# Graph attention and gated graph steps on one core: reciprocals, node-row scaling and the tail of the attention moved in program order

## What was changed

In ScalarE's program `gains` is cut into three parts: tiles 0 to 2 at the end of turn 1's first work, tiles 3 to 6 in turn 2 ahead of the edge columns, tiles 7 to 9 behind the excesses of block 1. The upper half of block 1 is evacuated in turn 1 instead of at the start of turn 2. `counts_out` also waits for the excesses of the block before. In VectorE's program `reciprocals(J - 2)` at the end of turn J becomes `reciprocals(J - 3)` behind the first one-hots of turn J, one turn later, and the last of them stands behind `gate_biases`. In the tail VectorE's `weigh(9)` goes ahead of `reciprocals(8)`, and `first_back(0)` ahead of `reciprocals(9)`; TensorE's `aggregate(9)` goes ahead of the hidden gates of chunk 1; ScalarE takes `first_gates(0)` and `attention_in(1)` earlier and `excesses(9)` later.

```diff
--- before.py
+++ after.py
@@ -553,6 +553,8 @@
                 act.wait_ge(K.countT, n + 1)
                 if later(n):
                     act.wait_ge(K.probs, n)
+                    if isinstance(n, int):
+                        act.wait_ge(K.excess, n)
                 a.activation(count[:], smallf[:, 0:NP], ACT.Copy, accum_out=total).then_inc(K.counted, 1)
 
             def excesses(n):
@@ -600,18 +602,23 @@
                 act.wait_ge(E1.w_T, 1)
                 a.copy(wT[:, W_EDGE:NWT], psD.rearrange("p (t o) -> p t o", o=P)).then_inc(E1.w_sb, 1)
 
-            def gains():
-                a.activation(s_gain[:], s_up[:], ACT.Exp).then_inc(S0.s_gain, 1)
-                act.wait_ge(S0.s_gain, 1)
-                for i in range(NT):
+            def gains(tiles):
+                if tiles[0] == 0:
+                    a.activation(s_gain[:], s_up[:], ACT.Exp).then_inc(S0.s_gain, 1)
+                    act.wait_ge(S0.s_gain, 1)
+                for i in tiles:
                     last = a.activation(Wh[:, i], Wh[:, i], ACT.Copy, scale=s_gain[:, i:i + 1])
-                last.then_inc(S0.gained, 1)
+                if tiles[-1] == NT - 1:
+                    last.then_inc(S0.gained, 1)
+
+            def upper_half(J):
+                evac(J, 1)
+                if 2 * J + 5 < NW:
+                    window_cells(2 * J + 5)
 
             def turn(J):
-                if there(J - 1):
-                    evac(J - 1, 1)
-                    if 2 * J + 3 < NW:
-                        window_cells(2 * J + 3)
+                if there(J - 1) and J != 2:
+                    upper_half(J - 1)
                 if J == 1:
                     score_row()
                 if there(J - 3):
@@ -623,13 +630,16 @@
                 if J == 1:
                     falls()
                     edge_sides()
+                    gains(range(0, 3))
+                    upper_half(1)
                 if J == 2:
+                    gains(range(3, 7))
                     edge_columns()
                 if there(J - 1):
                     counts_out(J - 1, count_sum[:, J - 1:J])
                     excesses(J - 1)
-                if J == 1:
-                    gains()
+                if J == 2:
+                    gains(range(7, NT))
 
             def falls():
                 act.wait_ge(S0.s_fall, 1)
@@ -744,13 +754,13 @@
             attn_out(NT - 3, NT - 3)
             attention_in(0, 0)
             counts_out(NT - 1, count_sum[:, NT - 1:NT])
+            first_gates(0)
             attn_out(NT - 2, NT - 2)
-            first_gates(0)
-            excesses(NT - 1)
+            attention_in(1, 1)
             first_new(0)
-            attention_in(1, 1)
             attn_out(NT - 1, NT - 1)
             first_gates(1)
+            excesses(NT - 1)
             attention_in(2, 2)
             first_new(1)
             second_norm(0, 0)
@@ -1021,8 +1031,8 @@
             def turn(J):
                 if there(J):
                     one_hots(2 * J, ranges[J][0])
-                if J == 3:
-                    reciprocals(0)
+                if there(J - 3):
+                    reciprocals(J - 3)
                 if there(J - 1):
                     read_digits(J - 1)
                 if J == 1:
@@ -1034,8 +1044,6 @@
                     one_hots(2 * J + 1, ranges[J][1])
                 if there(J + 1):
                     ranges[J + 1] = tile_ranges(dve, J + 1)
-                if J >= 3:
-                    reciprocals(J - 2)
 
             def peaks():
                 dve.wait_ge(S0.s_rows, 1)
@@ -1051,6 +1059,7 @@
             for J in range(NT):
                 turn(J)
             gate_biases()
+            reciprocals(NT - 3)
 
 
             def totals():
@@ -1173,11 +1182,11 @@
 
             read_digits(NT - 1)
             weigh(NT - 2)
+            weigh(NT - 1)
             reciprocals(NT - 2)
-            weigh(NT - 1)
             first_front(0)
+            first_back(0)
             reciprocals(NT - 1)
-            first_back(0)
             layer_sum(0, 0)
             variances(0, 0)
             totals()
@@ -1671,9 +1680,9 @@
             aggregate(NT - 2)
             gates_x(0, 0, 0, 0, 0)
             residual(1, 4)
+            aggregate(NT - 1)
             cell_free(0)
             gates_h(0, 1, 1, 1)
-            aggregate(NT - 1)
             gates_x(0, 1, 1, 1, 1)
             nodes_turn(0, 0)
             pe.wait_ge(X.sum, 1)
```

## The program it belongs to

```python
N, E, D, ALPHA = 1250, 20000, 128, 0.2
# first layer: attention over the edges, then one GRU cell
Wh = h @ W.T + b_W
e = leaky_relu((Wh @ a_src)[src] + (Wh @ a_dst)[dst] + a_b[0], ALPHA)
m = segment_max(e, dst)
ex = exp(e - m[dst])
denom = segment_sum(ex, dst)
attn = ex / where(denom > 0, denom, 1.0)[dst]
h_prime = segment_sum(attn[:, None] * Wh[src], dst) + h @ res_W.T + res_b
x = x + gru(h_prime, h)
# second layer: layernorm and relu, then four steps of typed messages
h = relu(layernorm(x))
for _ in range(4):
    trans = einsum('nd,tod->tno', h, W_edge) + b_edge[:, None, :]
    a = segment_sum(trans[argmax(edge_attr, 1), src], dst)
    h = gru(a, h)
out = x + h
```

## Baseline

| | |
|---|---|
| median of 3 runs | 425.48 us (425.25 to 427.06) |
| the profiled execution | 426.4 us, span 424.4 us |
| mean granted TensorE clock | 0.974 |
| busy | PE 367.2 us, PEld 247.0, DVE 265.5, ACT 150.5, POOL 100.6 |
| chain that ended last | PE 69%, DVE 18%, issue 5%, ACT 4% |

### Its profile

One profiled execution on the slowest core, in us unless ns is written; L12 is line 12 of the kernel. 1 busy time (PEld: TensorE's weight loads), 2 busy tenths in 40 slices (PEclk: granted clock), 3 DMA queues, 4 the chain that ended last, 5 costly groups with the idle time before them and its releaser, 6 DMA issues.

```text
span 424.4 us, 6625 instructions
## 1 busy us (share of the span) xinstructions
PE 367.2 (87%) x2057; PEld 247.0 (58%) x2057; DVE 265.5 (63%) x797; ACT 150.5 (35%) x333; POOL 100.6 (24%) x139
## 2 busy tenths in 40 slices
PE   1479758878798978888999999999999999999993
PEld 0457434656555866533557574756746575747792
DVE  6899958899989548686274544444443545434144
ACT  3354565444454535533122231322322232213021
POOL 3101100000000001010477400777003774007300
PEclk9999987999989989999999999999999999999997
DMA  5200000000000000112224201133202242012200
GB/s 146 73 1 2 0 2 1 2 1 2 2 1 2 0 2 0 49 51 102 73 53 151 81 34 74 45 105 100 87 2 93 58 148 87 26 74 52 56 14 23
DMA packets 14498, 19.88 MB, mean 47 GB/s; under 512 B 2591, under 2 KB 7728, under 8 KB 14460
## 3 DMA queue, kind: packets, MB, share of 16 engines
q1 hardware_dynamic: 10276, 12.90, 8.6%
q0 software_dynamic: 2912, 5.97, 5.7%
q10 hardware_dynamic: 1272, 0.54, 0.5%
HBM read 8.27 MB, written 11.13 MB: 46 GB/s over the span
## 4 chain that ended last, share of the span: by engine, by line
PE 69%; DVE 18%; issue 5%; ACT 4%; DVEq 2%; POOL 1%; DMA 0%; SPq 0%; ACTq 0%; POOLq 0%
PE small L1626 28%; PE big L1608 7%; PE small L1505 6%; PE big L1468 6%; DVE scores L986 3%; DVE cell_hot L967 3%; PE small L1482 3%; PE small L1647 2%; PE small L1660 2%; PE big L1571 1%; DVEq L967 1%; PE small L1571 1%; PE small L1562 1%; PE small L1573 1%; DVE digit_words L1137 1%
## 5 line engine op out<-in xcount | busy, mean ns | idle before, releaser
L1626 PE MATMUL small<-nibbles,store 128*128 128x384 fp8e4 (+1 forms) x640 | 125.8, 353 | 1.6 <-DVE store L1141 0.8
L482 POOL DMA_INDIRECT scores<-messages,w_gat x91 | 87.9, 966 | 120.5 <-DMA messages<-store 94.0
L1626 PEld LDWEIGHTS small<-nibbles,store 128*128 128x128 f16 x640 | 62.3, 98 | 64.6 <-issue 7.5
L967 DVE TENSOR_SCALAR cell_hot<-iota,cell_w,fields 128x320 bf16<-128x320 f16 x231 | 64.9, 358 | 0.9 <-issue 0.3
L1468 PE MATMUL big<-cell_hot,store 128*128 128x320 bf16 x231 | 44.8, 331 | 15.2 <-DVE cell_hot L967 12.9
L740 ACT CAST store<-digit_words 128x512 f16<-128x512 f32 x40 | 24.6, 618 | 81.6 <-DVE digit_words L1137 81.6
L1137 DVE TENSOR_TENSOR digit_words<-big,edge_rows 128x512 f32<-128x512 f32 x40 | 27.4, 690 | 40.0 <-PE big L1608 40.0
L1468 PEld LDWEIGHTS big<-cell_hot,store 128*128 x231 | 31.6, 145 | 26.1 <-issue 23.3
L1608 PE MATMUL big<-wT,h 128*128 128x512 f32 x80 | 38.6, 599 | 2.3 <-ACT h L736 2.3
L468 POOL TENSOR_TENSOR rstd<-var_e,power 128x2 f32<-128x2 f32 x5 | 3.5, 694 | 135.8 <-DVE var_e L1125 135.8
L1080 DVE SCALAR_TENSOR_TENSOR cell_hot<-rz,cell_hot 128x256 f32<-128x256 f32 (+2 forms) x29 | 11.0, 380 | 36.1 <-ACT cell_hot L711 36.1
(11 more groups left out here) (262 smaller groups left out, 489.5 us busy)
## 6 DMA issues: line engine op xcount, KB each, us to landing
messages<-store SPq DMA_DIRECT2D x40, 256.0 KB, 2.0
scores<-messages,w_gat POOLq DMA_INDIRECT x91, 2.6
xn<-in_x SPq DMA_DIRECT2D x1, 576.0 KB
out<-xn SPq DMA_DIRECT2D x4, 128.0 KB
store<-in_edge_attr SPq DMA_DIRECT2D x1, 256.0 KB
wn<-in_L_gnn_W_edge SPq DMA_DIRECT2D x1, 256.0 KB, 6.3
wn<-in_L_gnn_Wi ACTq DMA_DIRECT2D x1, 192.0 KB, 3.8
wn<-in_L_gnn_Wh_g ACTq DMA_DIRECT2D x1, 192.0 KB, 6.0
```

The costliest lines, as they stand in the source:

```text
L482: g.indirect_dma_start(out=rows16[:, u].rearrange("p a f -> p (a f)"), out_offset=None, in_=table_rows[s % 2][:], in_offset=bass.IndirectO ...
L967: last = v.tensor_scalar(half_hot[:, (before + q) % RING], iota[:, b * HALF:(b + 1) * HALF], cell_w[:, j % CELL_SETS, bass.ds(tile, 1)], f ...
L1626: last = mm(bank[:, 0:w], m16[s % 2][:, i, t, part], A8[:, t % 2, i, lo:lo + w, t // 2], start=(i == 0 and part == 0 and t == 0), stop=(i ...
```

## A guess before measuring

VectorE was taken to pace the attention, so time saved there reaches the end unless another engine becomes last. Terms 5.5 + 2.2 + 1.5 = 9.2 us off 425.5 gave 416.3; predicted 416.6 us, range 413.8 to 419.5.

## Measured

New time over old: 0.9776, so faster.

| | before | after |
|---|---|---|
| median | 426.06 us (4 runs, 425.25 to 427.06) | 416.63 us (4 runs, 415.33 to 417.00) |
| ratio | | 0.9776, 95% interval 0.9759 to 0.9793 |
| profiled span | 424.4 us | 415.0 us |
| busy PE, DVE, ACT | 367.2, 265.5, 150.5 us | 364.1, 265.3, 150.9 us |

What follows compares the result with a forecast made beforehand.

Steps and rivals of the forecast that it cites:

- First gap: Block 1's digits: VectorE idles 5.18 us while ScalarE scales node rows; evacuating the upper half earlier was to gain 5.5 us.
- Reciprocals: Ends of turns: VectorE's 3.2 us of waits for aggregations vanish, block 9's share partly replaced; 2.2 us gain.
- Tail: After weigh(9): last aggregation starts at about 150.5 instead of 153.51, less gates and late excesses; 1.5 us gain.
- The counter-argument: Features and gathers after 160 us: denser TensorE work lowers the clock, ten microseconds more, about 427 us; slower chance 0.02.

## Review

### Why the prediction was right, and where one term hid two others

The change moved work in the attention of a kernel that took 426.06 us, and 416.6 us were predicted for it, a little above the 416.3 us of its own sum; it took 416.63 us (ratio 0.9776, 0.9759 to 0.9793). The main cause of the gain is that ScalarE now evacuates the upper half of block 1 before it scales the node rows: the part with this evacuation and the split scaling, alone, took 419.44 us against 425.75, ratio 0.9868, so 5.6 of some 9.5 us.

- **First gap, 5.5 us predicted.** The step was that VectorE waits 5.18 us for the digits of block 1, which ScalarE could have evacuated in its own idle time. Right: in the traces the stretch from block 0's digits to block 2's fell from 29.77 to 24.16 us, 5.6 us. With the evacuation alone moved and the ten scalings left in one piece the kernel took 420.61 us, ratio 0.9900; so 4.3 us are the evacuation's place, and by the traces about 1.1 us are the three parts, which put 1.2 us of ScalarE's work into its idle time ahead of the counts. The 0.9 us that the last three scalings were to cost ahead of the first aggregation is there (0.97 us before edge_rows), and TensorE's next count ran at full clock, as forecast (2.34 us instead of 4.10).
- **Reciprocals, 2.2 us predicted.** The step was that VectorE's waits for the aggregations vanish, except part of block 9's. Alone this took 423.74 us, ratio 0.9949, so 2.2 us (1.1 to 3.2). After the full change the waits had fallen from 3.2 us to 0.4, and in block 9 0.97 us of waiting for the last evacuation stood where 0.23 had been. In the traces of before and after the blocks gained 3.07 us. What goes beyond the forecast is a piece that it did not see: behind the digits of block 6 VectorE had waited 1.22 us because TensorE's count ran at a low clock (granted 0.59 from 116 to 120 us, 3.66 us instead of 2.34). In a kernel with the old reciprocals whose count kept the clock that wait was 0.41 us and the block 0.80 us shorter, so 2.3 us are the reciprocals' own, as the step said. Moving the reciprocals halves TensorE's idle time there, 1.58 to 0.83 us, and the count took 2.34 us in all four profiles with the move, over 3.6 us in three of the four without. That the kernel with this move alone measured 2.2 us as well is partly luck: its trace has the 3.07 us, and loses 1.4 us between the digits of blocks 0 and 2, where the move does not reach.
- **Tail, 1.5 us predicted.** The step was that the last aggregation starts 3 us earlier, less the gates that now follow it and what the late excesses hold up. It started 2.8 us earlier, counted from the digits of block 9. As a net sum the term holds in the two traces, 3.62 - 1.09 - 1.09 = 1.44 us, but that is in part luck: a clock loss of some 1.6 us that went away makes good most of what two new losses take. The earlier weighing and aggregation gain 2.0 us, and 3.6 against a profile in which the clock fell during the old tail, as it did in two of five (last aggregation 4.01 us before, 2.47 after). The excesses, taken by ScalarE behind the gates of chunk 1, give 1.1 us back, as the prediction said they would. What it did not say is the third piece: TensorE then idles 1.47 us, and its next four feature matmuls took 3.18 us instead of 1.98, which costs 1.1 us again. So the tail alone was worth nothing (425.67 us, ratio 0.9997, 0.9981 to 1.0013), and on top of the other two parts about 1.0 us (the changed kernel with the old tail: 417.81 us, ratio 0.9800 against 0.9776; the intervals overlap). With the excesses moved into ScalarE's earlier idle time, right behind the copy of block 9's counts, both losses vanish and the changed kernel takes 414.77 us, ratio 0.9732.

The three parts alone sum to 5.6 + 2.2 + 0.1 = 7.9 us, and together they measured 9.5. The difference is within the intervals, and the traces show one place for it: with the reciprocals alone and with the tail alone the stretch between the digits of blocks 0 and 2 took 31.13 us each, 1.4 us more than before, mostly because the count of block 0 took 3.11 us instead of 2.33 and that of block 1 4.45 instead of 4.10. With the early evacuation block 1's count ran at full clock in all the profiles of it, and the stretch took 25.2 us at most. How many of the executions that were not profiled lost this 1.4 us is not known, so the worth of a small part alone is uncertain by about as much. The counter-argument, that denser work would lower the clock after 160 us and cost ten microseconds, did not come: from layer sum 2 to the end both traces take 253 us. A clock loss did come, but of 1.1 us, at 155 us, and behind idle time, not behind dense work.

The slow matmuls stood behind idle times of 1.47, 1.58 and 2.12 us. The Trainium skill, TensorE: Matmul & The Clock Gate, section HAM oscillation, tells of a kernel in which TensorE's waits for a DMA between bursts let the clock fall, so that the next burst starts cold. The rows agree in kind, and they also show that such a gap need not do it: one profile of four with 1.58 us and three of five with 2.11 or 2.12 us kept the full clock.

VectorE's gate arithmetic stood 1.00 us behind the totals of a check, which waited for the excesses. The Trainium skill, PSUM — Partial Sum Buffer, section Engine vs sequencer instructions, says that ScalarE's and VectorE's queues are strictly first in, first out. The trace agrees: nothing that VectorE had behind them in its program started before them.

What stays open: no run set the clock by itself, so that it was the idle time that lowered it is read from where the slow stretches stand, and from the one line that removed gap and slow stretch together. Why the same gap lowers the clock in one profile and not in another is not shown.

### What to carry to other kernels

When an engine that paces waits for a short step of another engine, look whether a long task with a later deadline stands ahead of that step in program order, and cut it so that its pieces fit into that engine's idle rows. Put work that only a check needs where its engine is idle, and not where it fits the order of the text: its consumer blocks everything behind it. Judge each part of a reordering alone: a sum that comes out right can hold a part that is worth nothing. And look in the trace of such a part for stretches that its edit does not reach: what differs there is not its doing.

### What the runs showed of the hardware

The granted clock of TensorE sometimes fell behind a short idle time in the middle of dense work. Behind 1.58 us of idle time the count of 12 matmuls took 3.66, 3.79 and 3.90 us in three profiles and 2.34 us in a fourth. Behind 2.11 or 2.12 us it fell in two profiles of five: in one the next two gate matmuls took 1.22 us where they took 0.70 in the others, in one the aggregation a little later took 4.01 us where it took 2.40. Behind 1.47 us four feature matmuls took 3.18 and 2.83 us instead of 1.98, in both profiles with that gap. At the place of the first a gap of 0.83 us did not do it in four profiles, and at that of the last a gap of 0.47 us did not in six. Length alone does not decide, as the cases of 1.58 and 2.11 us went both ways. Gaps of 1.36 to 1.39 us between the digits of blocks 3 and 4 in four profiles had no slow stretch behind them. The place of one line moved 2.2 us in the trace although the wait that it made was 1.00 us.

Profiles of kernels that differ only further down can differ by over 1 us in a stretch that they share. Digits of block 0 to digits of block 2 took 29.77 us before and 31.13 us in two kernels with the same instruction order up to there, by where the low clock fell.
